# Two layers of attention and feed-forward on eight cores: another opening, low halves on GpSimd, and a bank of its own for the last batch's chain

### What is the reference?

```python
# layer 0
t1 = ln(tgt, g1, be1)
tgt = tgt + self_attn(t1, mask) + (memory @ Wg.T + bg)
tgt = tgt + relu(ln(tgt, g2, be2) @ W1.T + b1) @ W2.T + b2
# layer 1
x = ln(tgt);  tgt = tgt + block_sparse_causal_attn(x)   # a router on sequence 0 picks 64-row blocks
x = ln(tgt);  tgt = tgt + cross_attn(x, memory)
x = ln(tgt);  tgt = tgt + relu(x @ ff_w1.T + ff_b1) @ ff_w2.T + ff_b2
# x, memory: (32, 256, 256) f32; 16 heads of 16; hidden width 1024
```

### What does the change do?

Opening: the small vectors are loaded first; of the row biases one row is loaded instead of 128 copies, and TensorE spreads it by a product with a row of ones; the start products of rows 1 and 4 are new; the bias steps of VectorE get an order of their own (y), apart from the splitting of units; the first build's keys are stacked from ScalarE's queue; GpSimd's constants come later. Low halves of the 14 units without a gain are made on GpSimd. In the last batch tro, out and tr4 use bank T2 and the second pair of XH, XL, and have a letter of their own (z) in the orders. All orders are written anew: before the first scores TensorE has 8 u and 8 b (10 and 8 before), and behind the last head's products 28 f and 4 z (22 f before, the last batch's tro, out and tr4 among them).

```diff
-START_PRODUCTS = [n for n in UNITS if n in NORM_OF or n in ROW_OF]
+PLAIN_ROWS = {"row1": 1, "row4": 4}
+START_PRODUCTS = [n for n in UNITS if n in NORM_OF or n in ROW_OF] + list(PLAIN_ROWS)
...
-        "uuuubbbuububbububbussbsbstsutbststabatusbatatbusustaasatsuatstaustassaatstsuttasastuaastttsaasasatbts"
+        "uububbuubbuububbssstssuttsbsubtausatabatbtubsstasauatsssabtatutsautaatstuasastasstsuatusatstsatuauat"
...
-        "tffstasfftfafafttffffffafaffffffffffffffffffffff"
+        "aasatafttafftaffaaffzfffzzfffffzffffffffffffffffff"
...
+    if is_last(stage, b) and name == "out" or engine == "tensor" and is_last(stage, b) and name in ("tro", "tr4"):
+        return "z"
...
-    if name in ("up1", "up3") and is_last(stage, b):
+    if name in ("up1", "up3", "tro", "out", "tr4") and is_last(stage, b):
         return 2
...
-        def side(stage_name):
-            return 1 if stage_name in ("build0", "build1", "build2", "route") else 0
+        def side(stage_name, b):
+            return 1 if stage_name in ("build0", "build1", "build2", "route") or is_last(stage_name, b) else 0
...
+                    if g:
+                        sp.dma_start(KS[r][at, :, :], parts[c][:, pk, 1, :]).then_inc(sem(f"stack{r}"), 16)
...
+            sp.dma_start(smalls[:, :], small).then_inc(sem("small_loaded"), 16)
             load_x(0)
-            sp.dma_start(smalls[:, :], small).then_inc(sem("small_loaded"), 16)
-            sp.wait_ge(*loaded(1))
-            sp.dma_start(R[:, :, :], rows[:, 0:5, :]).then_inc(sem("rows_loaded"), 16)
-            sp.dma_start(bg_row, rows[:, 5, :]).then_inc(sem("bg_loaded"), 16)
+            sp.dma_start(R[0:1, :, :], rows[0:1, 0:5, :]).then_inc(sem("rows_loaded"), 16)
+            sp.dma_start(gate_row[:, :], rows[0:1, 5, :]).then_inc(sem("rows_loaded"), 16)
...
+            def split_low(u, n):
+
+                pool.wait_ge(sem("w_high"), n + 1)
+                at = slice(n * UNIT, (n + 1) * UNIT)
+                pool.tensor_tensor(WL[:, at], in_stage(n)[:, :, :].rearrange("p a b -> p (a b)"), WH[:, at],
+                                   ALU.subtract).then_inc(sem("w_low_pool"), 1)
...
+            def stack_keys(g, c):
+
+                act.wait_ge(sem("qk_low"), 2 * g + c + 1)
+                r = ring(g, c)
+                for slot, pk in enumerate(KSLOTS):
+                    act.dma_start(KS[r][slot * HD:(slot + 1) * HD, :, :],
+                                  parts[c][:, pk, 1, :]).then_inc(sem(f"stack{r}"), 16)
...
+                    r = (ROW_OF | PLAIN_ROWS)[u]
+                    ins = pe.matmul(T[p % 2][:, 0, :], one_row[:, :], R[0:1, r, :], start=True, stop=u in PLAIN_ROWS)
+                    if r == 0:
+                        pe.matmul(T[p % 2][:, 0, :], one_row[:, :], gate_row[:, :], start=False, stop=False)
```

More of the change, by code:

```diff
@@ L60 @@
 ROW_OF = {"o0": 0, "o1": 2, "o2": 3}
-START_PRODUCTS = [n for n in UNITS if n in NORM_OF or n in ROW_OF]
+PLAIN_ROWS = {"row1": 1, "row4": 4}
+START_PRODUCTS = [n for n in UNITS if n in NORM_OF or n in ROW_OF] + list(PLAIN_ROWS)
 SP_OF = {n: i for i, n in enumerate(START_PRODUCTS)}
+BIAS_STEPS = [n for n in UNITS if n in SP_OF or n == "v2"] + list(PLAIN_ROWS)
 RING_P, RING_T = 3, 3
@@ new lines @@
+        "assfttaaftssbtassbbffffttbabstaastafbbfftabssffstffftaafsfstatffsfatastfsfftaasftfsfbstabffffsstataa"
+        "bbsastfbbaftftastsfafbfstfastaffsfftfftsabastbtsafbaffbfsfstfbaatbftasfftsfbatbasstbabsfastabfftbfas"
+        "fftafffftsastfffftsastftfaasstfsaffatbatfasfffttbbstasasfbtbastfafstasbaffbsftfstffastatfafsatstsffa"
+        "tafsftasstfaftsafasttsfbsatsatafftffabtsbatsatsbsfbatfftassbtsffaastffffatffasffsaftftasstfaftsatfsb"
+        "atbsfsatstafbtbssatbsbtaaabattbsstaasastsatbsbtsatfsabtaatsbstfafsatsabtabtstssabtatsatasbstasttabsa"
@@ L120 @@
+        "attafsbtsbffastasatbbsattasbtsaatstsabstaasbtastbststsaasbtaatsbatsftasbtsatafsfstatsabaststfsabtast"
+        "affstasbfastftffatsbaaftsftasftasatfffsstafatsbtftfssaffaatstafsftastsbbatasbatsbsttaasbtastbsattsba"
+        "afstbsafatfstsaabttabsastbfstabsatfstfaatsfstfasftftsfaafstsaftffsftaasftstaafstfsftasfaatstfsfatsts"
+        "aasatafttafftaffaaffzfffzzfffffzffffffffffffffffff"
     ),
     "scalar": (
-        "wuuwwuntuwuwbuwuuwwwbubwuwuwnuwtwuueubwhweehehehbehweuuuhwhwbuuwuwewweheuhehuwheehuewuhheueewhuehhuh"
@@ L128 @@
-        "eehheehtehhehheehehnhetehefghehfeghhfgfgtntfgffggfg"
+        "uuwwnuwtwuuwbuwnwbkuwuuwwubwtweueuwhehuhweuwuekbhueehuhwwbwheuuweuhweuwhebhehuheehwehuwhweuwuehehueh"
+        "eehuhwehuehuehehnettthbeheehehbnhthebnfgheefthgehfehegehfgehehehttehhbeehhenbehtnbhefgheehfgethheefg"
+        "hfhegbheenhetththbheheehbehnbtnethfghefgehfegehhefgheehhheetthhbeehehbnethehbhenftgehfehgheefhheeghe"
+        "ehfghehheeehthhteehbehheehbehnhetebnhefhgeefghehfhgetfgheheheehehthbeehehbeehnbhhethhetheeehhebhhtee"
@@ L129 @@
+        "heheehbehnhebhehethehheeheehhebhhetnhbeehehebhehehethehtehehehebheheheehbhehteehehehehbenhthetehnhfe"
+        "gheethhefhgeehfhehgheefehghebhehetehehehhebhenehbheehtehhtehehtebehhehehhebnehetehbhehfegehhfegheehf"
+        "ehgehfhegheehehehtehheeehhnhethhefghfgtfgfgntfgfgfgfg"
     ),
     "vector": (
-        "unuutubuuuububunuutmmuumbmlmlmmlublluuullummbuusmmlmluslmulmlmuumlmlsmlmululmlusunmmllmsmlmtttmllbml"
-        "fsnnlbmlmmltbmlmllmmslmlmtlsmlmlmlmlfsmllmttllbmsmfnlmlnbmltnlmmmbsmlltbmllmbsmllmmbfttltlmslmmbflml"
@@ L133 @@
[L133 to L137, removed]
+        "gnnyuyutuyubyybyybummytymmlumyllumbmluymlsbylylmmmuumluslymblylmlmulmsyllmymmulmslmlyumlmylylysmlmun"
@@ new lines @@
+        "lmlmmtttsmbllfmnllbnmtlsbmlmlmlmlmsmtlmlmllmsflmttmlmblfnmmslnbltlmmlbmlmsnlmmlltblmmblsmmlbftllttms"
+        "lbmlmmflnlbnmlsmbttmlmlmlsmllmmlmlsmlfmlttlmlsbmfnlnmblmtlmlbsmltmmlmlmlmsllmmllsmmllmmlfmlstmlmltlb"
+        "mmllfsnmlbmlnmltmblmsmlmlllmsmtmlmlmlfmlsmltlmbmmlflnmbsmlnmbllstllmmmltmslmlmbllmtmlmsmllbflmmlsmbl"
+        "lmmltlmmlsmlnmllsmblltmmlbfmmlslmblmlmslmtmlltmlmsmlmlmblmlmslmlbmlltmmsmlflmnlmnlbmmlsltmlmtmllsmtl"
+        "mllmmlslmmlmlmlmlsblmmfltmslmlfmlnmblmlsmlmblmltmlltmslmlmtmbsllmflnmlmblmsmltmllmlsmlmlbmlmmlsmlmll"
@@ L138 @@
+        "mmlsmlmlfmltmllmfmnslmlmsltlllstzntffffff"
     ),
     "gpsimd": (
-        "nbrbknkbbboboornorkobnnborrfbffoofkobnonbnfbrffookfbonbonrforbffofobnnbrobffofforobnrbnofboffrfobonr"
-        "bobrnooborbobonboorobbobonnbofbofofofrrbobonboronbboofrbfoffonoofffofornr"
+        "nnpubukuuububpuurouboukbuobounuropbunronbkfboffofrobnkonbrfnfobfrfobnonrkfrfobfofbobnnobfrrfobofofbo"
+        "onnrbfbforfrfobonboborobnoobbonoboorboboobrnnbrofobfoffboonbrborobonboofrbfoffonofooffnfrr"
     ),
     "sync": (
-        "xmmkkkkxxcmkmckwxckkmckkkckkkckckkkkckkckkkksksss"
+        "xmmkkkkxcxmckkwmkxkcmckkkkckkckckkkkkckckkkkkssss"
@@ L219, in acts_on, with line_of @@
     return name in ACTS[engine] or name.rstrip("0123456789") in ACTS[engine]
-def line_of(engine, name, stage):
+def line_of(engine, name, stage, b):
+    if is_last(stage, b) and name == "out" or engine == "tensor" and is_last(stage, b) and name in ("tro", "tr4"):
+        return "z"
     if engine != "tensor":
@@ L231, in pieces_of @@
 def pieces_of(engine, letter):
-    return [x[1:] for x in PIECES if acts_on(engine, *x[1:]) and line_of(engine, *x[1:3]) == letter]
+    return [x[1:] for x in PIECES if acts_on(engine, *x[1:]) and line_of(engine, *x[1:]) == letter]
 def order(named):
@@ L342, in program @@
         keep_q = sb("keep_q", [P, TT])
+        gate_row = sb("gate_row", [1, D])
+        one_row = sb("one_row", [1, P])
         spare = sb("spare", [P, KC, S])
@@ L400, in free_to_use @@
             elif bank < 2:
-                eng.wait_ge(sem("start_read"), len(START_PRODUCTS))
+                eng.wait_ge(sem("bias_read"), len(BIAS_STEPS))
         def bank(name, stage_name, b):
@@ L426, in program, with by_vector, low_made @@
         STAGED = {2: last_staged(4), 3: last_staged(1), 4: last_staged(2)}
+        def by_vector(u):
+            return u in NORM_OF
+        def low_made(u):
+            mine = [n for n in UNITS if by_vector(n) == by_vector(u)]
+            return sem("w_low" if by_vector(u) else "w_low_pool"), count(mine, u)
         def loaded(n):
@@ L461, in load_x @@
                 if b in STAGED:
-                    sp.wait_ge(sem("w_low"), STAGED[b])
+                    sp.wait_ge(*low_made(UNITS[STAGED[b] - 1]))
+                    sp.wait_ge(sem("start_product"), len(START_PRODUCTS))
                 sp.dma_start(X[b][:, :, :], x_v[b]).then_inc(sem(f"x_loaded{b}"), 16)
@@ L477, in load_router @@
             def load_router():
-                sp.wait_ge(sem("w_low"), len(UNITS))
+                sp.wait_ge(*low_made(UNITS[last_staged(0) - 1]))
+                sp.wait_ge(sem("start_product"), len(START_PRODUCTS))
                 sp.dma_start(router_w1, rw1).then_inc(sem("rw1_loaded"), 16)
@@ L515, in _ @@
             pool.memset(ident[:, :], 0.0).then_inc(sem("pool_zeroed"), 1)
```

(130 more changed lines are left out.)

19 lines of the change are left out of this document (removed).

### What did one profiled run look like?

The page is one execution under the profiler, slowest core; times in us unless marked ns, Lnnn a source line. Parts: engine busy times, 40 slices in busy tenths (PEclk is TensorE's granted clock), DMA queues, the critical chain, the costliest instruction groups (busy, mean ns, idle before and its releaser), DMA issues.

```text
span 520.7 us, 13358 instructions; the slowest of 8 cores (511.7 to 520.7 us)
## 1 busy us (share of the span) xinstructions
PE 449.6 (86%) x4598; PEld 412.3 (79%) x4598; DVE 412.5 (79%) x1277; ACT 403.3 (77%) x934; POOL 200.8 (39%) x293
## 2 busy tenths in 40 slices
PE   3786888799999899999989978888899989998757
PEld 3676777689988889989979867777789978977747
DVE  1556989997997997997886999999977998797212
ACT  2425968889988779879978888988799898979323
POOL 1244211455355346254355364414342534521410
PEclk9996957799999999999999999999899999999959
DMA  5574853223221121123022142231301221300000
GB/s 136 189 149 116 185 141 81 63 59 86 64 72 47 39 59 38 47 59 82 7 61 63 32 118 67 71 84 50 95 22 42 59 65 45 94 27 3 21 0 20
DMA packets 56003, 35.90 MB, mean 69 GB/s; under 512 B 6016, under 2 KB 52096, under 8 KB 55936
## 3 DMA queue, kind: packets, MB, share of 16 engines
q1 hardware_dynamic: 51760, 27.44, 21.0%
q10 hardware_dynamic: 4176, 7.60, 5.4%
HBM read 13.53 MB, written 1.05 MB: 28 GB/s over the span
## 4 chain that ended last, share of the span: by engine, by line
PE 55%; DVE 23%; ACT 8%; issue 6%; SPq 3%; DMA 3%; POOL 2%; ACTq 0%; DVEq 0%; PEldq 0%; POOLq 0%
PE PT L1014 11%; PE T L972 10%; PE T L974 8%; PE T L973 8%; PE SC L1003 5%; DVE PL L802 5%; PE AV L1030 5%; DVE PR L783 4%; ACT PR L638 3%; PE T L1050 3%; PE T L952 2%; DVE bn L813 2%; DVE rest L853 2%; DVE WL L759 2%; DMA smalls<-small 1%
## 5 line engine op out<-in xcount | busy, mean ns | idle before, releaser
L802 DVE TENSOR_TENSOR PL<-PT,PH 128x512 f16<-128x512 f32 (+1 forms) x208 | 131.4, 642 | 23.2 <-ACT PH L625 22.6
L625 ACT ACTIVATE PH<-PT 128x512 f16<-128x512 f32 (+1 forms) x208 | 115.5, 565 | 30.2 <-PE PT L1014 26.4
L1014 PE MATMUL PT<-ident,PR 128*128 128x128 f32 x768 | 125.3, 286 | 14.9 <-ACT PR L638 9.4
L638 ACT ACTIVATE PR<-PR,nmax 128x256 f32<-128x256 f32 (+1 forms) x288 | 120.7, 480 | 7.3 <-DVE nmax L783 5.7
L1014 PEld LDWEIGHTS PT<-ident,PR 128*128 128x128 f32 x768 | 88.9, 146 | 24.3 <-ACT PR L638 16.9
L1003 PE MATMUL SC<-KS,QS 96*128 96x256 bf16 (+1 forms) x416 | 78.9, 278 | 7.7 <-ACT PR L638 2.5
L972 PE MATMUL T<-XH,WH 128*128 128x256 f32 x232 | 74.7, 322 | 6.4 <-DVE XL L822 4.1
L1030 PE MATMUL AV<-V,PH 128*128 128x49 bf16 x768 | 66.5, 188 | 4.2 <-DVE PL L802 3.0
L576 POOL TENSOR_TENSOR hl<-hf,hh 128x512 fp32r<-128x512 f32 x32 | 41.1, 1286 | 72.1 <-ACT hh L713 71.8
L973 PE MATMUL T<-XL,WH 128*128 128x256 f32 x232 | 67.9, 293 | 0.0
L974 PE MATMUL T<-XH,WL 128*128 128x256 f32 x232 | 67.7, 292 | 0.0
(11 more groups left out here) (133 smaller groups left out, 1057.6 us busy)
## 6 DMA issues: line engine op xcount, KB each, us to landing
QS<-parts SPq DMA_DIRECT2D x156, 64.0 KB, 2.7
KS<-parts SPq DMA_DIRECT2D x156, 64.0 KB, 2.6
X<-weights ACTq DMA_DIRECT2D x17, 256.0 KB, 3.7
ctx_tok<-ctx_in SPq DMA_DIRECT2D x9, 256.0 KB, 3.0
spare<-weights ACTq DMA_DIRECT2D x6, 256.0 KB, 4.6
hf<-weights ACTq DMA_DIRECT2D x6, 256.0 KB, 2.8
X<-x SPq DMA_DIRECT2D x5, 256.0 KB, 3.7
mask_add<-mask SPq DMA_DIRECT2D x5, 256.0 KB, 3.9
```

The lines of the kernel that those rows point to most:

```text
L625: act.activation(PH[j % RING_T][:, blocks(a), :], PT[j % 2][:, blocks(a), :], ACT.Copy).then_inc(sem("p_high"), 1)
L638: ins = act.activation(probs, scored, ACT.Exp, bias=nmax[:, j % RING_P, qt:qt + 1], scale=-1.0)
L802: dve.tensor_tensor(PL[j % RING_T][:, at, :], PT[j % 2][:, at, :], PH[j % RING_T][:, at, :], ALU.subtract).then_inc(sem("p_low"), 1)
L1014: ins = pe.transpose(PT[j % 2][:, block_of(kc, qt), :], PR[:, j % RING_P, qt, kc * P:(kc + 1) * P], ident[:, :])
```

### What were the times without the change?

| | before |
|---|---|
| median of 3 runs | 522.24 us (521.83 to 522.83) |
| profiled execution | 522.5 us, span of its slowest core 520.7 us |
| spans of the 8 cores | 511.7 to 520.7 us |
| busy of the slowest core | TensorE 449.6, VectorE 412.5, ScalarE 403.3, GpSimd 200.8 us |
| 128x512 f32 subtraction, mean | 1.29 us on GpSimd (hl), 0.68 us on VectorE (WL) |
| loading of the row biases | 640 KB and 128 KB |
| one stacking issue on the sync queue | 0.60 us, 12 for each half of a build |

### What did the forecast say?

Three regimes were taken as the limits: the opening's chain of waits, then throughput with VectorE busiest, then the last batch's chain with TensorE mostly idle. 522.2 - 4 - 2 - 7 = 509 us, 8 in 10 between 500 and 517.

### Did it help?

The edit saved 3.2% of the run time.

| | before | after |
|---|---|---|
| median of 4 runs | 522.13 us (521.83 to 522.83) | 505.74 us (503.74 to 506.90) |
| ratio | | 0.968, 95% interval 0.9643 to 0.9717 |
| span of the slowest core, profiled | 520.7 us | 505.1 us |
| spans of the 8 cores, mean | 517.2 us | 501.3 us |

The change made the kernel 3.2% faster, 16.4 us by the medians.

What follows compares the result with a forecast made beforehand.

Steps and rivals of the forecast that it cites:

- The end, 7 us: Last batch's chain: ten half-products of batch 3, 60 matmuls, move into its gaps and the clock should stay up; net 7 us.
- The earlier start, first scores 6 us sooner: Opening: earlier small vectors, 768 KB less loaded, 8 instead of 10 start products, stacking on two queues; first scores 6 us sooner.
- about 4 us of it should reach the end: After the opening: what follows is bound by throughput, so of the 6 us gained about 4 us should reach the end.
- The low halves, 2 us: From 52 to 78 us: 14 low halves off VectorE free 9.5 us, but TensorE and ScalarE come next; counted 2 us.
- The way to the other side: Opening: GpSimd's slower low halves come late in its queue and the opening loses more; 526 us, slower by over 0.2% 0.09.

### Why was the prediction right, and where its terms were not?

Predicted was 509 us, from 522.2 us less 4 us for an earlier start, 2 us for the low halves and 7 us for the end. Measured was 505.74 us. The way and the range held, and so did the mechanism of the end; its size was 2 us short, and the 4 and the 2 did not hold as two terms.

*The end, 7 us.* The mechanism held: ten half-products of batch 3's feed-forward, 60 matmuls, move from before the last batch's chain (attention output, projection, norm, transposes) into it, where TensorE had idle time. The term was too small. On the mean of the cores the stretch behind the last head fell from 35.5 to 28.4 us although it took 33 of these matmuls in, and heads 177 to 208 fell by 1.9 us, 9.0 us in all. With the end changed alone, joined to the rest of the kernel before, the gain was 6.4 us by the ratio, and the stretch behind the last head came to 28.3 us. The filling is the cause: with batch 3 put ahead of the chain again, all else kept, the kernel took 517.9 us, and the stretch behind the last head 39.5 us. The chain itself did not get shorter, 11.3 us for 11.2 from its transposes to the first up product; it starts 5.4 us sooner behind the last head, as batch 3 and its hidden buffer no longer stand ahead of it. The bank and the halves of its own bring nothing without the new order: with the new opening and the old order of the end the kernel took 518.7 us with them and 517.9 us without. By the kernel's text the new order needs them, because batch 3's sum stands open in the bank that the last batch would use; no run tried it without.

The rest of the gain behind the last head is the clock, 1.9 us of it: from the last batch's first up product to the end the same matmuls took 17.1 us before and take 15.2 us now. Before, 9.8 us behind the last head ran at half speed, matmuls 0.21 us apart for 0.12; on the slowest core this began at about 494.3 us, after TensorE had waited 1.50 us behind the transposes, and 0.1 us is left of it in the kernel after. The Trainium skill, "TensorE: Matmul & The Clock Gate", Part 1, has two levels, 1.2 and 2.4 GHz, the lower as the default and after idle time. Behind the last head the trace agrees: the granted clock is 0.50 where the matmuls stand 0.21 us apart and 1.00 where they stand 0.12 apart. In the opening of the kernel after the lower level lasted to 49.9 us on the slowest core, although TensorE had no gap from 12 to 36 us; there the measurement decides.

*The earlier start, first scores 6 us sooner.* They came 7.4 us sooner. The step "about 4 us of it should reach the end" failed as a term of its own: with the 14 low halves put back on VectorE, all else kept, the first scores were still 5.4 us sooner than before, but the kernel was 2.1 us behind before at head 32 and 1.0 us behind at head 176.

*The low halves, 2 us.* This is the step that was mis-sized. Put back on VectorE they cost 8.8 us (514.5 us), some of it waits for ScalarE at their places in the order; and moved to GpSimd in the kernel before they brought nothing (523.5 us, ratio 0.9977 to 1.0077). So 4 and 2 were not two terms to be added. With the early start and the low halves on VectorE, heads 2 to 32 took 5.7 us longer than in the kernel after, and VectorE was busy 5.8 us longer in them, so in size the loss is VectorE's added work. And the low halves alone put GpSimd, 1.28 us for each, ahead of the values' remainders and the next norm. Together they gave 6.9 us at head 176. That this is near the 6 that were summed is luck, as neither term brought alone what it was put at.

*GpSimd's price.* A low half takes 1.27 us there for 0.68 us on VectorE, 1.9 times as long. The Trainium skill, "GPSIMD Engine Reference", 3.1 Elementwise, has 1.96 times for an addition of two f32 tensors with N = 2048; the trace, with 512 elements, agrees. The way to the other side that the prediction named, late low halves in GpSimd's queue, is what the low halves alone showed; in the new orders they stand where GpSimd has room, busy 9.06 of 26 us from 52 to 78 us on the slowest core.

The main cause, then: of the 16 us, about 9 come from filling the last batch's chain with batch 3's feed-forward, and about 7 from the earlier first scores and the low halves on GpSimd, which pay only together. The 7 are shown for the two together; how much of them is the clock stays open, as the cores of the kernel after spend 13.6 us less at the lower clock up to head 32 than before (55.2 us for 68.8). What stays open besides: how much of the earlier start is due to the smaller load of the biases, to the small vectors ahead of x, to the keys' stacking from a second queue, or to the order of the start products; these weren't taken apart. Nor is how far a better place in the order would change the price of the low halves on either engine.

### What carries over to other kernels?

A dependent chain at the end of a kernel is cheap to fill if some independent work is kept back for it, and this needs a buffer and a bank that the chain doesn't share with that work; without the work the bank is worth nothing. When two limits lie behind one another, here a late start and the work of VectorE that follows it, the parts of a change may have no prices of their own: ask what each would bring with the other undone. And work given to an engine with room can still hold up what stands behind it in that engine's order.

### What did the runs show of the hardware?

In these traces a VectorE operation with both operands in SBUF took longer when a GpSimd operation on 128x512 had begun shortly before it. In the timeline of the kernel after (start us, us, engine, line, operation), the first of two gain-scaled low halves took 1.52 us where others take 0.48:

```profile
14.00 1.28 POOL L601 TENSOR_TENSOR WL<-hf,WH 128x512 fp32r<-128x512 f32 x1 [1.05 <-ACT WH L651]
14.05 1.92 DVE L797 SCALAR_TENSOR_TENSOR WL<-X,smalls,WH 128x256 fp32r<-128x256 f32 x2
```

In the kernel before two such took 2.79 us, begun 0.06 us behind a GpSimd subtraction:

```profile
24.79 1.16 POOL L562 TENSOR_TENSOR parts<-rest,parts 128x512 bf16<-128x512 f32 x1
24.85 2.79 DVE L759 SCALAR_TENSOR_TENSOR WL<-X,smalls,WH 128x256 fp32r<-128x256 f32 x2
```

A GpSimd cast with one operand did the same in the kernel before: a low half that began 0.27 us behind it took 0.83 us. Beside a GpSimd power operation on 128x2 (0.92 us) VectorE kept its 0.48 us. Where VectorE began first, its 0.48 us stayed and GpSimd's subtraction took 1.46 us for 1.27. The Trainium skill, "GPSIMD Engine Reference", Specifications, has the SBUF interfaces shared between the two engines, with contention for VectorE's instructions with two SBUF inputs; these rows agree, and the small power operation shows none of it.
